# Outlook attention after window attention: the norm moved to GpSimd, the order of the units changed, and the values' copies out of PSUM split over two engines

**Trace summary.** One profiled execution on the slowest core, in us unless ns is written; L12 is line 12 of the kernel. 1 busy time (PEld: TensorE's weight loads), 2 busy tenths in 40 slices (PEclk: granted clock), 3 DMA queues, 4 the chain that ended last, 5 costly groups with the idle time before them and its releaser, 6 DMA issues. The chain is left out here.

```text
span 8045.0 us, 187660 instructions
## 1 busy us (share of the span) xinstructions
PE 6743.1 (84%) x67716; PEld 5170.3 (64%) x67716; DVE 5371.1 (67%) x8662; ACT 4419.6 (55%) x11427; POOL 1382.2 (17%) x1487
## 2 busy tenths in 40 slices
PE   7999999999999999999966776777777777776776
PEld 5777777777777777777755565565565565565565
DVE  6878788887878888787865555555555555555554
ACT  4555555555555555555536555556555555555554
POOL 1111111111111111111112122122121121121221
PEclk9999999999999999999987888888888888888888
DMA  1110101111010111101012222222322322322322
GB/s 41 36 48 24 48 24 48 36 36 48 24 48 24 48 38 34 48 24 48 24 40 50 61 59 65 62 59 65 71 50 65 73 48 65 74 50 61 74 54 69
DMA packets 525880, 394.37 MB, mean 49 GB/s; under 512 B 419794, under 2 KB 519027, under 8 KB 519220
## 3 DMA queue, kind: packets, MB, share of 16 engines
q1 hardware_dynamic: 525364, 387.26, 19.5%
HBM read 233.02 MB, written 154.14 MB: 48 GB/s over the span
## 5 line engine op out<-in xcount | busy, mean ns | idle before, releaser
L951 DVE STREAM_TRANSPOSE t<-z 128x1536 f32<-128x1536 f32 x576 | 1000.5, 1763 | 599.4 <-ACT z L931 599.3
L1007 PE MATMUL l_bank<-t,vbd 128*64 128x144 f32 (+2 forms) x12288 | 922.3, 319 | 522.5 <-DVE rb L1101 467.0
L931 ACT ACTIVATE z<-a 32x126 f32<-32x126 f32 (+1 forms) x4608 | 1205.2, 293 | 277.9 <-DVE t L951 108.3
L1007 PEld LDWEIGHTS l_bank<-t,vbd 128*64 128x64 f32 x12288 | 873.5, 160 | 589.0 <-DVE rb L1101 462.6
L358 POOL TENSOR_TENSOR prob<-prob,rtotal 128x1176 f32<-128x1176 f32 x256 | 559.5, 2186 | 3569.0 <-DVE rtotal L353 3569.0
L240 PE MATMUL l_bank<-xn,wqkv 96*128 96x392 f32 (+1 forms) x3072 | 1080.1, 498 | 45.7 <-ACT q L251 42.1
L970 PE MATMUL l_bank<-wv,xn 96*64 96x96 f32 x14336 | 813.5, 288 | 352.2 <-ACT vbd L984 329.7
L970 PEld LDWEIGHTS l_bank<-wv,xn 96*64 96x64 f32 x14336 | 785.4, 168 | 373.9 <-ACT vbd L984 350.8
L240 PEld LDWEIGHTS l_bank<-xn,wqkv 96*128 96x128 f32 (+1 forms) x3072 | 569.7, 189 | 533.4 <-ACT q L251 62.2
L274 PE MATMUL l_bank<-wqkv,xn 96*128 96x192 f32 (+1 forms) x4096 | 782.2, 332 | 0.0
L392 ACT ACTIVATE pt<-l_bank 128x384 f32<-128x384 f32 x1024 | 474.7, 489 | 525.1 <-PE l_bank L367 524.9
(11 more groups left out here) (106 smaller groups left out, 9777.9 us busy)
## 6 DMA issues: line engine op xcount, KB each, us to landing
x<-in_x SPq DMA_DIRECT2D x32, 2352.0 KB, 13.0
x_scratch<-x SPq DMA_DIRECT2D x32, 2352.0 KB, 10.6
pooled<-x_scratch SPq DMA_DIRECT2D x512, 147.0 KB, 3.2
rb<-x_scratch SPq DMA_DIRECT2D x128, 294.0 KB, 3.4
rb<-x_scratch SPq DMA_DIRECT2D x384, 98.0 KB, 3.1
out<-rb SPq DMA_DIRECT2D x128, 294.0 KB, 3.2
out<-rb SPq DMA_DIRECT2D x384, 98.0 KB, 2.8
wqkv<-in_w_qkv SPq DMA_DIRECT2D x1, 436.5 KB
```

Source lines behind the costliest of these rows:

```text
L931: act.activation(diagonal, src[:, qy, p0:p1, :, :], ACT.Copy).then_inc(signal, 1)
L951: dve.transpose(t[:, hp, REGION[k]:REGION[k] + NCOL * 32].rearrange("p (y x l b) -> p x y b l", y=K, l=32, b=2), z[:, k, :].rearrange("p ( ...
L1007: mm = pe.matmul(OB[k % 6][64 * tile:64 * tile + 64, slot * NCOL:(slot + nk) * NCOL], vbd[:, V_TILES * (q % 2) + NM * (q // 2) + m, hp, :] ...
```

**Old kernel.**

| | before |
|---|---|
| time, median of 3 | 8056.32 us (8051.8 to 8064.5) |
| the profiled execution's own time | 8046.75 us |
| its span in the profile | 8045.0 us |
| mean granted TensorE clock | 0.914 |
| TensorE matmul busy | 6743.1 us (84%) |
| VectorE busy | 5371.1 us (67%) |
| ScalarE busy | 4419.6 us (55%) |
| GpSimd busy | 1382.2 us (17%) |
| first matmul of layer 2's values | at 4204.93 us |

**Task.**

```python
# layer 1 (outlook attention), per image; K = 3, KK = 9, 6 heads of 32 channels
x = _gn(x)                                             # group norm, 32 groups
v = x @ Wv                                             # values
patches = ...                                          # 3x3 patches of v, stride 2 -> [28*28, 9, heads, 32]
pooled = x.reshape(Bn, h, 2, w, 2, C).mean(axis=(2, 4))
a = softmax((pooled @ Wa + ba) * SCALE, axis=-1)       # [28*28, heads, 9, 9]
out = einsum('bnhpq,bnqhd->bnphd', a, patches)
y = scatter-add of out back to the 3x3 patches
x_in + (y @ Wp + bp)                                   # residual
```

**Patch.** The norm's four pieces of a chunk all go to GpSimd, which takes scale and shift from a small tile that VectorE copies per image. The head pair 2 is scaled, spread, turned and used first (units 0 and 3 now need only it); its spread for the second half moves ahead of the loop's turn. Each copy of values out of PSUM is split: rows 0 to 63 (even heads) by ScalarE, rows 64 to 127 (odd heads) by VectorE. SyncE's order of loads and stores changes, the scratch tensor between the layers is laid out by channel, so that a residual load has 3 DMAs in place of 4, and GpSimd joins the halves of `y` after unit 3 in place of unit 5.

```diff
-        UNITS = [((0, 0), (1, 0)), ((0, 2), (1, 2)), ((2, 0), (2, 2)),
-                 ((0, 1), (1, 1)), ((0, 3), (1, 3)), ((2, 1), (2, 3))]
+        UNITS = [((2, 0), (2, 2)), ((0, 0), (1, 0)), ((0, 2), (1, 2)),
+                 ((2, 1), (2, 3)), ((0, 1), (1, 1)), ((0, 3), (1, 3))]
+        PAIRS_IN_TURN = [2, 0, 1]
...
-        def act_norm(act, i, n):
-        def dve_norm(dve, i, n):
...
+        def pool_norm(pool, i, n):
+            pool.wait_ge(x_loaded[n % NC], 32 * (NORMS // NC * i + n // NC + 1))
             if n == 0:
+                at(pool, v_raw, 2 * V_BANKS * i)
+                at(pool, pooled_ready, 2 * NC * i)
+                pool.wait_ge(affine_ready, i + 1)
+            pool.sem_inc(passed, 1)
             c, first = n % NC, 2 * WIN * (n // NC) + SHIFT
+            for dst, src in (norm_piece(n, 0, 0, QS, SHIFT + 1, SHIFT + 1 + WIN, 0, WIN),
+                             norm_piece(n, 1, 0, QS, 11, XQ, 0, 5),
+                             norm_piece(n, 1, 1, QS, 0, 4, 3, WIN),
+                             (xn[:, c, 0, first:first + 2 * WIN, 1:4], rows[:, c, NWIN - 1, :, 4:WIN])):
+                piece = pool.tensor_scalar(dst, src, affine[:, 0, c:c + 1], affine[:, 1, c:c + 1], ALU.mult, ALU.add)
+            piece.then_inc(xn_raw, 1)
...
+        def act_values(act, i, g, kb):
+            dst, src = values_out(act, i, g, kb, 0)
+            act.activation(dst, src, ACT.Copy).then_inc(v_ready[0], 1)
+
+        def dve_values(dve, i, g, kb):
+            dst, src = values_out(dve, i, g, kb, 1)
+            dve.tensor_copy(dst, src).then_inc(v_ready[1], 1)
...
         # SyncE, one image
-                for pr in range(4):
-                    if norms and pr < 3:
-                        load_for_norm(i + 2, 2 * pr + 2)
-                        load_for_norm(i + 2, 2 * pr + 3)
-                    store(i, pr)
-                    if 0 < pr < 3:
-                        load_for_residual(i, pr + 1)
+                if norms:
+                    load_for_norm(i + 2, 2)
+                    load_for_norm(i + 2, 3)
+                store(i, 0)
+                if norms:
+                    load_for_norm(i + 2, 4)
+                load_for_residual(i, 2)
+                if norms:
+                    load_for_norm(i + 2, 5)
+                store(i, 1)
+                if norms:
+                    load_for_norm(i + 2, 6)
+                load_for_residual(i, 3)
+                if norms:
+                    load_for_norm(i + 2, 7)
+                store(i, 2)
+                store(i, 3)
...
         # GpSimd, one image: the end of it
-                    for hp in range(1, NHP):
-                        pool_scale(pool, i + 1, hp)
+                    pool_scale(pool, i + 1, 0)
+                    pool_scale(pool, i + 1, 1)
+                if norms:
+                    for n in range(NORMS):
+                        pool_norm(pool, i + 2, n)
...
         # VectorE, one image
+                for n, k in enumerate(ORDER):
+                    if front:
+                        dve_values(dve, i + 1, 0, 2 * n)
+                    dve_turn(dve, i, 1, 0, k)
+                    if front:
+                        dve_values(dve, i + 1, 0, 2 * n + 1)
...
+                    if front and pr == 0:
+                        for n, k in enumerate(ORDER):
+                            dve_values(dve, i + 1, 1, 2 * n)
+                            dve_values(dve, i + 1, 1, 2 * n + 1)
+                            dve_turn(dve, i + 1, 0, 2, k)
...
                     dve_residual(dve, i, pr)
-                    if norms:
-                        dve_norm(dve, i + 2, 2 * pr)
-                        dve_norm(dve, i + 2, 2 * pr + 1)
...
         # ScalarE, one image
                 for n, k in enumerate(ORDER):
                     if front:
-                        act_values(act, i + 1, 0, 2 * n)
-                    act_spread(act, i, 1, 2, k)
-                    if front:
-                        act_values(act, i + 1, 0, 2 * n + 1)
+                        act_values(act, i + 1, 0, n)
+                    act_spread(act, i, 1, 1, k)
                 if front:
+                    for kb in range(KINDS, V_BANKS):
+                        act_values(act, i + 1, 0, kb)
...
-                            for _ in range(ns):
-                                act_norm(act, i + 2, n)
-                                n += 1
+                    for k in ORDER:
+                        act_spread(act, i + 1, 1, 2, k)
```

More of the change, by code:

```diff
@@ L711, in outlook_layer @@
         YFIX = 12
+        SAVED = [0, 0, 0, 1, 3, 4]
         WRAPS = 3
@@ L737, in outlook_layer @@
         moved = sb("moved", [64, H])
+        affine = sb("affine", [CH, 2, NC])
         consts, zeroed, passed = sem("consts1"), sem("zeroed1"), sem("passed1")
-        normed = sem("normed")
+        normed, affine_ready = sem("normed"), sem("affine_ready")
         x_loaded = [sem(f"x_loaded{c}") for c in range(NC)]
@@ L822, in dve_norm, with dve_affine @@
-        def dve_norm(dve, i, n):
[L823 to L828, removed]
-            c, first = n % NC, 2 * WIN * (n // NC) + SHIFT
-            dst = xn[:, c, 0, first:first + 2 * WIN, 1:4]
-            dve.tensor_scalar(dst, rows[:, c, NWIN - 1, :, 4:WIN], scale, shift, ALU.mult, ALU.add).then_inc(xn_raw, 1)
+        def dve_affine(dve, i):
+            at(dve, xn_raw, NORMS * i)
+            dve.sem_inc(passed, 1)
+            dve.tensor_copy(affine[:, :, :], norm[:, :, bass.ds(i, 1), :].rearrange("p k a c -> p k (a c)")) \
+                .then_inc(affine_ready, 1)
@@ L863, in pe_logits @@
                 if jp < 2:
-                    pe.wait_ge(v_ready, 2 * V_BANKS * i + V_BANKS - 1 + jp)
+                    wait_values(pe, 2 * V_BANKS * i + V_BANKS - 1 + jp)
                 else:
@@ L933, in act_spread @@
         def act_spread(act, i, g, hp, k):
-            unit = 2 * NHP * i + NHP * g + hp
-            act.wait_ge(a_ready, NHP * i + hp + 1)
+            turn = PAIRS_IN_TURN.index(hp)
+            unit = 2 * NHP * i + NHP * g + turn
+            act.wait_ge(a_ready, NHP * i + turn + 1)
             at(act, t_ready, KINDS * (unit - 1) + ORDER.index(k) + 1)
@@ L945, in dve_turn @@
         def dve_turn(dve, i, g, hp, k):
-            unit = 2 * NHP * i + NHP * g + hp
+            unit = 2 * NHP * i + NHP * g + PAIRS_IN_TURN.index(hp)
             dve.wait_ge(z_ready[k], SPREADS[k] * (unit + 1))
-            at(dve, o_raw, NU * UB * i + NU // 2 * UB * g - (UB if hp < 2 else 0))
+            at(dve, o_raw, NU * UB * i + NU // 2 * UB * g - (2 * UB if hp == 2 else 0))
             if k == EVEN_B:
@@ L952, in dve_turn, with wait_values @@
                           z[:, k, :].rearrange("p (x y b n) -> p x y b n", y=K, b=2, n=32)).then_inc(t_ready, 1)
+        def wait_values(pe, banks):
+            for par in range(2):
+                at(pe, v_ready[par], banks)
         def pe_values(pe, i, g):
@@ L960, in pe_values @@
                 if kb >= 2:
-                    pe.wait_ge(v_ready, V_BANKS * (2 * i + g) + kb - 1)
+                    wait_values(pe, V_BANKS * (2 * i + g) + kb - 1)
                 elif g == 0:
-                    at(pe, v_ready, V_BANKS * 2 * i - 1 + kb)
+                    wait_values(pe, V_BANKS * 2 * i - 1 + kb)
                 else:
@@ L974, in pe_values, with values_out @@
                 mm.then_inc(v_raw, 1)
-        def act_values(act, i, g, kb):
-            act.wait_ge(v_raw, V_BANKS * (2 * i + g) + kb + 1)
+        def values_out(eng, i, g, kb, par):
+            eng.wait_ge(v_raw, V_BANKS * (2 * i + g) + kb + 1)
             if kb == 0:
-                at(act, o_raw, NU * UB * (i - 1) + NU // 2 * UB * (g + 1))
+                at(eng, o_raw, NU * UB * (i - 1) + NU // 2 * UB * (g + 1))
             n0 = V_TILES * g + VB_TILES * kb
             n1 = min(n0 + VB_TILES, V_TILES * (g + 1))
[L982 to L987, removed]
+            rows64 = slice(64 * par, 64 * par + 64)
+            return (vbd[rows64, n0:n1, :, HD * par:HD * (par + 1)],
+                    VB[kb % 2][rows64, 0:(n1 - n0) * CH].rearrange("p (n h d) -> p n h d", h=NHP, d=HD))
+        def act_values(act, i, g, kb):
[4 more added lines that the diff above has]
+            dve.tensor_copy(dst, src).then_inc(v_ready[1], 1)
         def pe_unit(pe, i, u):
             g = u // 3
-            pe.wait_ge(v_ready, V_BANKS * (2 * i + g) + (3 if u % 3 == 0 else V_BANKS))
-            pe.wait_ge(t_ready, KINDS * NHP * (2 * i + g) + (KINDS * NHP if u % 3 == 2 else 2 * KINDS))
+            wait_values(pe, V_BANKS * (2 * i + g) + V_BANKS)
+            pe.wait_ge(t_ready, KINDS * NHP * (2 * i + g) + (KINDS if u % 3 == 0 else KINDS * NHP))
             for b in range(UB):
@@ L1023, in act_copy @@
                 elif u >= 3:
-                    act.wait_ge(yfix, YFIX * i + (3 if u < 5 else 4))
+                    act.wait_ge(yfix, YFIX * i + SAVED[u])
             first = OB[(UB * u + b) % 6][:, 0:1]
```

(137 more changed lines are left out.)

36 lines of the change are left out of this document (9 added, 27 removed).

**Predicted.** No engine was taken as full: TensorE waits in two places of layer 2. 15 + 9, plus 2, less 4 gives 22 us per image, 700 us over 32 images, less some 10; predicted 7350 us, 8 in 10 between 7120 and 7640.

**Effect.**

| | before | after |
|---|---|---|
| time, median | 8054.06 us (8046.48 to 8064.5, 4 runs) | 7434.02 us (7429.74 to 7435.74, 4 runs) |
| span of the profiled execution | 8045.0 us | 7433.9 us |
| mean granted TensorE clock | 0.914 | 0.948 |
| TensorE matmul busy | 6743.1 us (84%) | 6602.3 us (89%) |
| VectorE busy | 5371.1 us (67%) | 5396.9 us (73%) |

The account below looks back on a forecast made before the run.

Parts of the forecast that it names:

- its two gains: Layer 2, per image: 15 us from units 0 to 2 and 9 us from the first half's values, together 24 us.
- Units 0 to 2 shrink from 30.9 to about 16 us, because the residual's loads come early: Layer 2's units 0 to 2: residual loads no longer stand behind norm-chunk loads, a gain of 15 us per image.
- GpSimd needs 1.5 to 2.5 us a chunk and stays hidden: Norm on idle GpSimd: 882-element chunk in four pieces, 12 to 20 us per image, hidden unless it runs late.
- The values of the first half shrink from 22.8 to about 14 us, because ScalarE loses half of its copies: Next image's first-half values: half of 12.9 us of copies leaves ScalarE, a spread moves ahead; gain 9 us per image.
- Other stretches give 2 us and new couplings take 4: Per image: second half's values and logits give perhaps 2 us; VectorE's values between turns and GpSimd's late wrap cost some 4.
- the 22 that were forecast: Layer 2's net gain per image, 22 us; over 32 images 700 us.
- The start costs some 10 us: Ahead of layer 2's loop: GpSimd's serial norms take some 10 us off the gain.

**Why the prediction was right in the total and wrong in one of its two gains.**

The main cause of the 620 us is that TensorE's first three units no longer wait for the residual: 14.9 us of wait per image before, 0.7 after. The stretch of these units gave 13.6 of the 20.1 us that an image lost. Loads of the residual had stood in SyncE's fixed order behind loads of norm chunks, and those behind norm pieces on ScalarE and VectorE. Moving the norm to GpSimd and nothing else gave 364 us (8060 to 7695 us); adding SyncE's new order gave 188 more (7507 us); the other parts of the change without the split of the copies gave 177 more (7330 us); and the split took 104 back (7434 us).

- **Units 0 to 2 shrink from 30.9 to about 16 us, because the residual's loads come early: right.** They took 17.3 us, 2.9 of them a gap at the turn of TensorE's loop that the longer wait had covered. The prediction did not say which part of the change brings the loads forward. The load that unit 1 needs was issued 15.7 us after the end of the projection before, 15.0 with SyncE's new order alone, 9.5 with the norm on GpSimd alone, and 2.7 with both. The order alone made the kernel slower (8140 us): ScalarE's norm pieces then waited 21.4 us an image for their loads in place of 16.0, with spreads and unit copies behind them.
- **GpSimd needs 1.5 to 2.5 us a chunk and stays hidden: right.** The four pieces took 682, 637, 499 and 382 ns on average, 2.1 us a chunk as they overlap a little, 16.9 us an image, and TensorE showed no wait for the norm in the image. The Trainium skill, GPSIMD Engine Reference, section Engine selection, calls one-input elementwise work "roughly line-rate" on GpSimd. The trace does not bear this out for such small pieces: the piece of 280 elements took 637 ns on GpSimd and 421 ns on VectorE, so 1.5 times as long.
- **The values of the first half shrink from 22.8 to about 14 us, because ScalarE loses half of its copies: wrong, this is the step that failed.** They took 23.6 us. The prediction had also put 10.8 us of TensorE's wait for copies into this stretch; 8.3 of them lay there (6.10 + 2.16) and 2.5 in the second half's values. ScalarE's load did fall (12.9 to 6.2 us of copies an image), but what counted was the order on the two engines. Three of ScalarE's copies stood ahead of one spread each and the other three behind the last spread, each spread waited for a turn on VectorE, VectorE's new copies stood ahead of its turns, and they waited for banks that TensorE could fill only after ScalarE's earlier copies. With ScalarE's six copies put ahead of the spreads, and nothing else changed, the stretch took 11.8 and 14.7 us in two images and the kernel 7310 us. With the split undone it took 18.5 us and the whole kernel 7330 us. The Trainium skill, PSUM — Partial Sum Buffer, section Engine vs sequencer instructions, says that the queues of ScalarE, VectorE and GpSimd are "strict FIFO"; the trace agrees: a bank that was ready at 6110.66 us was copied by ScalarE at 6117.12, behind a spread that waited 6.12 us.
- **Other stretches give 2 us and new couplings take 4: the size was off, in the other direction.** Units 3 to 5, the second half's values, the projection and the logits together fell from 12.7 + 13.5 + 21.2 + 18.1 = 65.5 us to 12.4 + 11.3 + 17.4 + 17.1 = 58.2 us. The projection gave 3.8 of these 7.3 us, and the prediction did not name it: 2.1 us of it was a wait for the residual on VectorE, and that wait was already gone with the norm on GpSimd and nothing else changed. So 13.6 us from units 0 to 2 and 7.3 us from these, less 0.8 us in the first half's values, make 20.1 us an image, near the 22 that were forecast, though 9 of the 22 never came. That the total came out near was luck in part: a gain that failed (9.8 us short) was made up by gains that were put too low (9.3 us).
- **The start costs some 10 us: too low, it cost about 20.** Layer 2's first matmul of values came 9.1 us later. Then the norm of the second image stood on GpSimd ahead of the scaling of the first image's attention, which began at 4276.84 us in place of 4237.02; TensorE's first unit came 32.0 us later and the loop's first values 19.9. The forecast's terms also add up to about 7362 us, not to the 7350 that it names.

What stays open: the 177 us between the kernel with only the norm moved and SyncE's order changed (7507 us) and the whole change without the split (7330 us) belong to the head pair that goes first, the spread moved ahead, the earlier join and the new layout of the scratch tensor together; these were not tried one by one. In one image of each, the first half's values fell from 21.6 to 18.5 us and the logits from 18.3 to 15.5, where ScalarE has one spread fewer, which fits the moved spread but does not show it.

**What to carry to other kernels.**

When one queue issues loads for several consumers in a fixed order, look at what each load waits for: a prefetch that waits for an engine can hold up a load that is needed now. Take the prefetch's consumer off the busy engines first and reorder the queue then: here the reorder alone moved the wait and cost 81 us, and after the move it gave 188. And before splitting work over two engines that already wait for each other, write down both orders: half the work on each is no gain if each half stands behind the other's, and moving the copies ahead may pass the wait on to the next buffer that is overwritten.

**What the runs showed of the hardware that was not expected.**

- VectorE took longer than ScalarE to copy the same 64 x 480 float32 from PSUM to SBUF: 627 against 537 ns on average over an image (the same mix of sizes).
- A gap at the turn of TensorE's loop came to light: in the image after, 2.93 us between the end of the projection and unit 0, with no releaser shown. VectorE's pass over the residual that unit 0 needs ran from 6078.50 to 6080.15 us, and unit 0 began at 6081.73. Over 26.3 images such waits are 78.1 us, 3.0 each. The loop ends two images before the last, and from there on the same place took 0.42 us (at 7267.16 us) and 0.43 us (at 7365.86). So the gap goes with the loop's turn; what in the turn takes the time, no run shows. Before, a longer wait for the residual lay over the same place.
- The clock fell after waits and added to them. In the first half's values the mean granted clock was 0.70 before and after, between the levels of 1.2 and 2.4 GHz. In the image after it was 1.00 up to 6102 us and 0.50 from 6104 to 6112, after a wait of 1.91 us and through one of 2.92. With the copies ahead of the spreads, one image had waits of 1.43 and 0.63 us and ran that stretch at 1.00 in 11.8 us, with 9.74 us of matmuls busy in place of 14.31; another fell to 0.50 from 6116 to 6120 us, after a wait of 1.92, and took 14.7 us at a mean of 0.77.
